# Three stages of a four-stage transformer kernel put into one program

**Profiler page.** How to read it: one execution, slowest core, us unless ns; L and a number is a source line. 1 busy time by engine, 2 the same in 40 slices (tenths; PEclk the granted TensorE clock), 3 DMA queues, 4 the chain that set the end, 5 groups by cost and what they waited for, 6 DMA issues and landing times. The chain is left out here.

```text
span 1005.5 us, 26015 instructions
## 1 busy us (share of the span) xinstructions
PE 821.3 (82%) x8254; PEld 626.8 (62%) x8254; DVE 650.6 (65%) x3029; ACT 578.5 (58%) x1442; POOL 425.4 (42%) x466
## 2 busy tenths in 40 slices
PE   5999999999843999998088899898873299999980
PEld 2566566665632888887055565665553199999980
DVE  3788888888850566565126756566665277787780
ACT  2676777777731465555136544546651168888871
POOL 3435555555551345445300424232334234555554
PEclk8999999999965999999569967879985599999995
DMA  3623232323213243441225301010000487777730
GB/s 98 249 61 98 67 95 68 95 68 84 57 48 90 84 133 103 126 132 46 47 94 161 123 22 43 22 41 27 31 22 31 137 230 211 207 212 206 193 100 0
DMA packets 105698, 99.65 MB, mean 99 GB/s; under 512 B 18021, under 2 KB 82032, under 8 KB 105563
## 3 DMA queue, kind: packets, MB, share of 16 engines
q1 hardware_dynamic: 91371, 72.25, 26.3%
q0 software_dynamic: 11616, 23.87, 6.8%
q10 hardware_dynamic: 2576, 1.87, 0.6%
HBM read 65.60 MB, written 38.60 MB: 104 GB/s over the span
## 5 line engine op out<-in xcount | busy, mean ns | idle before, releaser
L1285 POOL DMA_INDIRECT out<-d_y,d_dest x91 | 88.3, 971 | 84.4 <-ACT d_y L1344 40.5
L625 POOL DMA_INDIRECT scratch_x<-b_x,b_token x80 | 77.7, 971 | 105.6 <-ACT b_x L671 82.8
L535 POOL TENSOR_TENSOR a_prob<-a_prob,a_rinv 128x512 f32<-128x512 f32 x64 | 67.0, 1048 | 118.2 <-DVE a_rinv L494 117.3
L1310 PE MATMUL d_ps_h<-d_xsT,d_w 128*128 128x128 f32 x728 | 98.7, 280 | 0.1
L1320 PE MATMUL d_ps_y<-d_w_mine,d_hT 128*128 128x128 f32 x728 | 96.8, 277 | 0.0
L679 ACT ACTIVATE b_hT<-b_ps_h 128x320 f32<-128x320 f32 x128 | 55.9, 437 | 60.2 <-PE b_ps_h L650 50.0
L1310 PEld LDWEIGHTS d_ps_h<-d_xsT,d_w 128*128 128x128 f32 x728 | 90.1, 195 | 0.6 <-issue 0.4
L1320 PEld LDWEIGHTS d_ps_y<-d_w_mine,d_hT 128*128 128x128 f32 x728 | 89.4, 194 | 0.0
L858 POOL TENSOR_TENSOR c_x<-c_x,c_rescale 128x512 f32<-128x512 f32 x16 | 16.5, 1036 | 158.2 <-DVE c_res L1132 154.9
L865 POOL DMA_INDIRECT scratch_paired<-c_x,c_place x64 | 63.3, 989 | 41.4 <-DVE c_x L1204 24.8
L894 PE MATMUL c_ps_o<-c_v,c_probT 128*128 128x128 f32 x320 | 59.1, 323 | 24.4 <-ACT c_probT L982 23.2
(11 more groups left out here) (244 smaller groups left out, 2019.7 us busy)
## 6 DMA issues: line engine op xcount, KB each, us to landing
d_w<-scratch_w_pairs SPq DMA_DIRECT2D x91, 256.0 KB
b_w<-in_w SPq DMA_DIRECT2D x32, 256.0 KB
d_xs<-scratch_paired SPq DMA_DIRECT2D x91, 65.5 KB
scratch_slots<-a_zeros POOLq DMA_DIRECT2D x8, 650.0 KB, 4.8
b_xs<-scratch_slots SPq DMA_DIRECT2D x16, 325.0 KB, 3.3
a_xT<-in_xT SPq DMA_DIRECT2D x16, 256.0 KB, 4.2
a_kexp<-a_kT SPq DMA_DIRECT2D x128, 32.0 KB
scratch_x<-a_y SPq DMA_DIRECT2D x16, 256.0 KB
```

Source lines behind the costliest of these rows:

```text
L535: nc.gpsimd.tensor_tensor(e, e, rinv[t][:, :].rearrange("p (h a) -> p h a", a=1) .to_broadcast([P, H0, WIN]), ALU.mult).then_inc(sem["a_no ...
L625: pool.indirect_dma_start(dram["x1"], bass.IndirectOffsetOnAxis(token[par][:, t:t + 1], 0), x2[par][:, t, :], None, bounds_check=NT * P - ...
L1285: pool.indirect_dma_start(out_rows, bass.IndirectOffsetOnAxis(dest[m % LATE][:, 0:1], 0), y[m % LATE][:, :], None, bounds_check=NT * P - 1 ...
L1310: last = nc.tensor.matmul(p_h[n % 2][:, P * j:P * j + P], w1[q][:, e, P * k:P * k + P], xsT[n % 2][:, :], start=True, stop=True, skip_grou ...
```

**Starting point.**

| what | value |
|---|---|
| median of 3 runs | 1001.87 us (993.42 to 1006.33) |
| the profiled execution's own time | 1007.13 us |
| its span | 1005.5 us |
| TensorE busy | 821.3 us, 82% |
| VectorE busy | 650.6 us, 65% |
| ScalarE busy | 578.5 us, 58% |
| GpSimd busy | 425.4 us, 42% |
| 476.0 to 504.5 us (b to c): TensorE busy | 0.00 us of 28.5 |
| 773.0 to 800.0 us (c to d): TensorE busy | 1.50 us of 27.0 |
| 800.0 to 976.0 us (d): TensorE busy | 175.86 us of 176.0 |

**Task.**

```python
x = _layernorm(x + _L0_attn_ref(x, ...))   # banded attention, 8 heads
x = _layernorm(x + _L0_ffn_ref(x, ...))    # top-1 of 16 experts, 128 -> 512 -> 128, gelu
x = _layernorm(x + _L1_attn_ref(x, ...))   # causal attention, one head
x = _layernorm(x + _L1_ffn_ref(x, ...))    # top-2 of 8 experts, 128 -> 256 -> 128, silu
```

**Patch.** Stages b, c and d share one block, one set of semaphores and one span of SBUF allocations; each stage still gives its PSUM banks back to the next. The waits at a stage's end move to where the next stage uses the data. The first-weight loads of tiles 0 and 1 come before the wait for the scattered rows. The ring of late buffers in stage d goes from 32 to 24, and its 32 output semaphores become 3, one for each eight tiles.

```diff
@@ -89,13 +89,13 @@
         body(n // UNROLL, n % UNROLL)
 
 
-def phase_attention0(nc, dram, const, sem, ctx):
+def phase_attention0(nc, dram, const, sem, block, ctx, banks):
 
     def sb(name, shape, dt=F32):
         return ctx.enter_context(nc.sbuf_tensor("a_" + name, shape, dt))
 
     def ps(name, shape=(P, 512)):
-        return ctx.enter_context(nc.psum_tensor("a_ps_" + name, list(shape), F32))
+        return banks.enter_context(nc.psum_tensor("a_ps_" + name, list(shape), F32))
 
     wq, wk, wv, wp = (sb(n, [P, C]) for n in ("wq", "wk", "wv", "wp"))
     bqkv = sb("bqkv", [P, 3])
@@ -148,7 +148,6 @@
     p_av, p_pj = p_ap[:, 0:P], p_ap[:, P:P + C]
     eps, ident = const["eps"], const["ident"]
 
-    block = ctx.enter_context(nc.Block())
     x_rows = dram["x"].rearrange("b (t p) c -> b p t c", p=P)
     x1_rows = dram["x1"].rearrange("(b t p) c -> b p t c", p=P, t=TPS)
 
@@ -626,8 +624,6 @@
                                         x2[par][:, t, :], None, bounds_check=NT * P - 1, oob_is_err=False)\
                     .then_inc(sem[f"b_x2_out{par}"], 16)
         turns(pool, body)
-        for par in range(2):
-            pool.wait_ge(sem[f"b_x2_out{par}"], 16 * NCAP * E0 // 2)
 
     @block.tensor
     def _(pe):
@@ -806,6 +801,8 @@
             sp.dma_start(x1[par][:, :, :], x1_rows[b]).then_inc(sem[f"c_x1_in{par}"], 16)
 
         sp.dma_start(x1_var[:, :, :], dram["weight_of"].rearrange("b p t -> p b t")).then_inc(sem["c_x1_var_in"], 16)
+        for par in range(2):
+            sp.wait_ge(sem[f"b_x2_out{par}"], 16 * NCAP * E0 // 2)
         load(0, 0)
         load(1, 1)
         sp.wait_ge(sem["c_zero"], 1)
@@ -865,13 +862,13 @@
                     pool.indirect_dma_start(dram["paired"], bass.IndirectOffsetOnAxis(place[q][:, u:u + 1], 0),
                                             x3[q][:, u, :], None).then_inc(sem[f"c_scatter_out{q}"], 16)
         rows_of(pool, body)
-        for q in range(4):
-            pool.wait_ge(sem[f"c_scatter_out{q}"], 64 * NSEQ // 4)
 
     @block.tensor
     def _(pe):
         pe.wait_ge(sem["c_const_in"], 16)
         pe.wait_ge(sem["c_setup"], 5)
+        pe.wait_ge(sem["b_res"], NCAP * E0)
+        pe.wait_ge(sem["b_gelu"], 2 * (F0 // P) * E0)
 
         def body(it, s):
             t, par = s % TPS, (s // TPS) % 2
@@ -1206,17 +1203,17 @@
         rows_of(dve, body)
 
 
-def phase_pairs(nc, dram, const, sem, ctx):
+def phase_pairs(nc, dram, const, sem, block, ctx, banks):
 
     def sb(name, shape, dt=F32):
         return ctx.enter_context(nc.sbuf_tensor("d_" + name, shape, dt))
 
     def ps(name):
-        return ctx.enter_context(nc.psum_tensor("d_ps_" + name, [P, 512], F32))
+        return banks.enter_context(nc.psum_tensor("d_ps_" + name, [P, 512], F32))
 
     ident, seen, region, address, tile_at = (const[n] for n in ("ident", "seen", "pair_row", "address", "tile_at"))
-    N, IN, LATE, G, FC = PAIR_TILES, 8, 32, 8, F1 // P
-    LEAD, ROUNDS = 32, 6
+    N, IN, LATE, G, FC = PAIR_TILES, 8, 24, 8, F1 // P
+    LEAD, ROUNDS, AHEAD = 32, 6, 2
     ones16 = sb("ones16", [P, P], BF16)
     zeros = sb("zeros", [P, ROWP])
     all_at = sb("all_at", [P, LISTS + 1])
@@ -1261,6 +1257,11 @@
     @block.sync
     def _(sp):
         sp.wait_ge(sem["d_table"], 1)
+        for n in range(AHEAD):
+            at = sp.value_load(tile_code[0:1, n:n + 1], min_val=0, max_val=CODE_MAX)
+            sp.dma_start(w1[n][:, :, :], dram["w1_pairs"][at & 63]).then_inc(sem[f"d_w_in{n}"], 16)
+        for q in range(4):
+            sp.wait_ge(sem[f"c_scatter_out{q}"], 64 * NSEQ // 4)
         for n in range(N):
             q = n % IN
             if n >= IN:
@@ -1271,7 +1272,8 @@
                 sp.wait_ge(sem["d_tails_out"], 16 * NPAIR)
             at = sp.value_load(tile_code[0:1, n:n + 1], min_val=0, max_val=CODE_MAX)
             sp.dma_start(xs[q][:, :], block_rows[at >> 6]).then_inc(sem[f"d_xs_in{q}"], 16)
-            sp.dma_start(w1[q][:, :, :], dram["w1_pairs"][at & 63]).then_inc(sem[f"d_w_in{q}"], 16)
+            if n >= AHEAD:
+                sp.dma_start(w1[q][:, :, :], dram["w1_pairs"][at & 63]).then_inc(sem[f"d_w_in{q}"], 16)
 
     @block.gpsimd
     def _(pool):
@@ -1283,13 +1285,16 @@
             pool.wait_ge(sem["d_y_sb"], m + 1)
             pool.wait_ge(sem["d_dest"], m + 1)
             pool.indirect_dma_start(out_rows, bass.IndirectOffsetOnAxis(dest[m % LATE][:, 0:1], 0), y[m % LATE][:, :], None,
-                                    bounds_check=NT * P - 1, oob_is_err=False).then_inc(sem[f"d_out{m % LATE}"], 16)
-        for q in range(LATE):
-            pool.wait_ge(sem[f"d_out{q}"], 16 * ((N - 1 - q) // LATE + 1))
+                                    bounds_check=NT * P - 1, oob_is_err=False).then_inc(sem[f"d_out{m % LATE // G}"], 16)
+        for q in range(LATE // G):
+            pool.wait_ge(sem[f"d_out{q}"], 16 * sum(m % LATE // G == q for m in range(N)))
 
     @block.tensor
     def _(pe):
         pe.wait_ge(sem["d_ones"], 1)
+        pe.wait_ge(sem["c_seen"], NSEQ)
+        pe.wait_ge(sem["c_place"], NSEQ)
+        pe.wait_ge(sem["c_x3T_sb"], NSEQ)
         nc.tensor.matmul(p_t[:, 0:NPAIR], ones16[:, :], seen[:, :], start=True, stop=True).then_inc(sem["d_count_ps"], 1)
         pe.wait_ge(sem["d_code"], 1)
         nc.tensor.matmul(p_t[0:1, 0:P], code[:, :], ident[:, :], start=True, stop=True).then_inc(sem["d_code_ps"], 1)
@@ -1340,7 +1345,7 @@
             scalars = ln[g % (LATE // G)]
             act.wait_ge(sem["d_shift"], g + 1)
             if m >= LATE:
-                act.wait_ge(sem[f"d_out{q}"], 16 * (m // LATE))
+                act.wait_ge(sem[f"d_out{q // G}"], 16 * G * (m // LATE))
             nc.scalar.activation(y[q][:, :], res[q][:, :], ACT.Identity, bias=scalars[:, 4, j:j + 1], scale=scalars[:, 1, j:j + 1])\
                 .then_inc(sem["d_y_sb"], 1)
 
@@ -1440,7 +1445,7 @@
             if 0 <= n < N:
                 dve.wait_ge(sem[f"d_xs_in{n % IN}"], 16 * (n // IN + 1))
                 if n >= LATE:
-                    dve.wait_ge(sem[f"d_out{n % LATE}"], 16 * (n // LATE))
+                    dve.wait_ge(sem[f"d_out{n % LATE // G}"], 16 * G * (n // LATE))
                 nc.vector.tensor_scalar(dest[n % LATE][:, :], xs[n % IN][:, C:C + 1], 2.0 * NT * P, None, ALU.add)\
                     .then_inc(sem["d_dest"], 1)
             m = n - 1
@@ -1475,7 +1480,7 @@
                             newton(g, i)
 
 
-PHASES = (phase_attention0, phase_experts0, phase_attention1, phase_pairs)
+PHASES = ((phase_attention0,), (phase_experts0, phase_attention1, phase_pairs))
 
 
 class Semaphores(dict):
@@ -1499,10 +1504,13 @@
                  "pair_row": ctx.enter_context(nc.sbuf_tensor("pair_row", [P, TPS, NPAIR], F32)),
                  "address": ctx.enter_context(nc.sbuf_tensor("address", [P, LISTS + 1], F32)),
                  "tile_at": ctx.enter_context(nc.sbuf_tensor("tile_at", [P, 2], F32))}
-        for phase in phases:
+        for together in phases:
             sem = Semaphores(nc)
-            with ExitStack() as of_phase:
-                phase(nc, dram, const, sem, of_phase)
+            with ExitStack() as of_phases:
+                block = of_phases.enter_context(nc.Block())
+                for phase in together:
+                    with ExitStack() as banks:
+                        phase(nc, dram, const, sem, block, of_phases, banks)
 
             nc.clear_and_free_semaphores(list(sem.values()))
             nc.all_engine_barrier()
```

More of the change, by code:

```diff
@@ L558, in _, with phase_experts0 @@
             pool.wait_ge(sem[f"a_scatter_out{q}"], 64 * NSEQ // 2)
-def phase_experts0(nc, dram, const, sem, ctx):
+def phase_experts0(nc, dram, const, sem, block, ctx, banks):
     def sb(name, shape, dt=F32):
@@ L566, in ps @@
     def ps(name):
-        return ctx.enter_context(nc.psum_tensor("b_ps_" + name, [P, 512], F32))
+        return banks.enter_context(nc.psum_tensor("b_ps_" + name, [P, 512], F32))
     FC = F0 // P
@@ L737, in _, with phase_attention1 @@
         turns(dve, body)
-def phase_attention1(nc, dram, const, sem, ctx):
+def phase_attention1(nc, dram, const, sem, block, ctx, banks):
     def sb(name, shape, dt=F32):
@@ L745, in ps @@
     def ps(name):
-        return ctx.enter_context(nc.psum_tensor("c_ps_" + name, [P, 512], F32))
+        return banks.enter_context(nc.psum_tensor("c_ps_" + name, [P, 512], F32))
     ident, eps = const["ident"], const["eps"]
```

**Estimate beforehand.** The prediction took the order of work at the two seams, not any engine, as the limit where the change acts. Its sum was 1001.9 - 9 - 12 + 1 - 1 = 981 us, with a range from 972 to 990.

**Effect.** The edit saved 3.2% of the run time.

The changed kernel took 970.95 us (median of 4 executions, 969.77 to 984.54), and the kernel before, beside it, 1004.1 us (993.42 to 1007.79). The ratio is 0.9683, with a 95% interval of 0.9587 to 0.9778: faster. The profiled execution took 971.23 us with a span of 969.5 us, 36.0 us under the 1005.5 us of the trace before.

The account below looks back on a forecast made before the run.

Parts of the forecast that it names:

- 9 us are saved: Experts to attention: only a scatter's landing (3.2 us) and a row load (3.5 us) remain, so attention starts 9 us earlier.
- 12 us saved: Attention to pairs: plan ready at 779.9 us, second tile's rows leave at about 784.3 instead of 796.33, saving 12 us.
- The loads ahead: Before the pairs: two weight loads issued ahead of the second tile's rows, about 1.1 us each at the issuing engine.
- 1 us for the smaller ring: Pair stage: 24 late buffers freed in groups of eight make every eighth tile's destination wait for an output; costs 1 us.
- The feared way to 993 us: Pair stage: VectorE stalls about 1.5 us at each of nine group boundaries, passed to TensorE; within 2% had chance 0.45.
- 1 us back from fewer final waits: Kernel end: the shorter list of final waits may give back 1 us.

**Why the prediction was right in its direction, and short in its size.**

The forecast was 981 us, 21 us less than before, with faster by over 2% as the likeliest of three outcomes at 0.52. The first measurement was 970.95 us, 1 us below the range of 972 to 990; in twelve further executions the changed kernel took 978.24 us, inside it, against 1001.44 us for the kernel before. Whether the change is worth over 2% stays unsettled: the first ratio was 0.9683, and in the repeat it was 0.986 (0.982 to 0.990), while the medians there give 0.977.

**The main cause is the two drained stage boundaries.** In the kernel before, each stage waited for its scatters to land, cleared its semaphores and met at a barrier before the next stage did anything. Putting the stages into one program shortened the way from the last scatter of the experts to the first multiply of attention from 17.1 to 6.1 us, and that from attention's last rank multiply (the first of the group that gives the counts) to the pairs' first weights multiply from 27.9 to 16.4 us: 22.5 us together. With all four stages apart again and everything else of the change kept, the ratio to the kernel before was 0.9994 (0.9939 to 1.0049). Joining one boundary alone gave a ratio of 0.984 (0.9754 to 0.9926; experts and attention) and of 0.9879 (0.973 to 1.0029, which doesn't exclude 1; attention and pairs).

**"9 us are saved" before attention: too small by 2.** What is left there was summed as a scatter's landing of 3.2 us and a load of 3.5 us. They measured 2.16 us from the issue of the last scatter to that of the load, and 2.77 us to its use. The landing time was taken from the output scatters of another stage, and the load from rows at the other seam; in the changed kernel the experts' own scatters landed 2.2 us after issue in the median.

**"12 us saved" before the pairs: 11.5, by two misses that nearly cancel.** The plan took 5.7 us (749.17 to 754.87), against 5.5 summed. It was set from 774.4, which was read as the end of the counts: that is the end of VectorE's last operation of attention, and the counts were final at 773.91 (their last sum starts at 773.73 and takes 0.18 us). The two early weight loads and the wait behind them took 3.0 us at the issuing engine (756.00 to 759.00) where 2.2 were summed, so the rows of the second tile left 11.0 us sooner than before, and not 12; their load then took 2.79 us and not 3.40.

**The loads ahead: rightly counted as no gain.** The prediction charged them about 2.2 us of issue time. With them put behind the rows again, the rows of the second tile left 1.1 us sooner, but their load took 1.1 us longer, and the distance to the first multiply was the same 16.4 us. Loads of these rows took from 2.77 to 4.41 us in traces with one and the same order, so the order is not shown to be the reason.

**1 us for the smaller ring: about nothing.** The pair stage took 175.5 and 175.8 us with 32 buffers, and 174.8 to 177.1 us in the six traces of kernels with 24. In the changed kernel the wait that it was charged for is this one (waiter, what ended the wait, us in total, times, longest):

```profile
DVE d_dest L1449 <- DMA out<-d_y,d_dest: 1.8, 2, 1.0
```

It occurs at two tiles and costs VectorE 1.8 us; the stage as a whole was 0.7 us longer in that trace. The feared way to 993 us, a stall at nine group boundaries, did not come.

**1 us back from fewer final waits: nothing.** From the last multiply to the end both kernels take 29.7 us. This term and the one for the ring cancel in the sum, so that neither showed in the total.

**The step that failed is one that was not in the sum: attention taken as a constant.** The prediction took the savings at the two boundaries off one median and left the 268 us between them alone, without a reason. In the two traces attention differed by 15.9 us, 70% of what the boundaries gave. Three stretches of the kernel before, from 75 us after attention's first multiply, at the clock of 0.51, then 0.92, then 0.65, with TensorE's busy time and instructions first in the row:

```profile
579.50:594.50 15.00, 15.00 (x49) 9.75 (x50) 10.27 (x56) 6.55 (x19) 5.05 (x5) 0.51 0.12 36
594.50:609.50 15.00, 13.07 (x76) 9.36 (x75) 8.93 (x52) 7.22 (x20) 4.43 (x5) 0.92 0.11 33
609.50:624.50 15.00, 13.72 (x66) 10.31 (x65) 8.44 (x45) 8.32 (x23) 3.61 (x4) 0.65 0.08 26
```

and of the changed kernel, again from 75 us after attention's first multiply:

```profile
570.20:585.20 15.00, 12.50 (x79) 8.66 (x77) 10.12 (x56) 9.55 (x27) 5.05 (x5) 1.00 0.11 35
585.20:600.20 15.00, 12.53 (x80) 8.71 (x79) 10.67 (x58) 9.28 (x27) 5.04 (x5) 1.00 0.12 38
600.20:615.20 15.00, 12.65 (x80) 8.86 (x79) 11.02 (x63) 9.54 (x28) 5.05 (x5) 1.00 0.12 36
```

At the full clock, 2.4 GHz, TensorE gets 79 or 80 multiplies done in 15 us and idles for about 2.4 us of them; at 0.51, nearly all the time at the lower level of 1.2 GHz, it gets 49 done and does not idle: it has become what attention waits for. The Trainium skill ("TensorE: Matmul & The Clock Gate", A second HAM failure mode) tells of a kernel whose frequent short idles between groups of multiplies go with a clock that swings between the two levels. The rows above agree in that attention runs at either level and idles; no run here shows what makes the clock fall.

Whether those 15.9 us belong to the change was tried from four sides. With the short boundary only before attention, attention took 265.2 us; with the long boundary there and the short one behind it, 256.1 us; with the stand of TensorE before attention put back into the changed kernel, 264.3 us; with all four stages apart, 265.3 us. So the length of the stand before attention doesn't set it by itself. Over all executions on one chip (12 of the changed kernel, 23 of the one before) the means are 20.9 us apart, which the 22.5 us of the two boundaries cover without any help from attention (the four programs with the rest of the change kept lie 17.6 us above the changed kernel by the same means), and the kernel before also came down to 985.96 us in one of them. The first measurement had drawn three of its four executions at 970 us: what it showed beyond the boundaries' 22.5 us was, as far as these means tell, the luck of four executions and not something that the change does.

What stays open: why the clock falls where it does. Of eight traces, the three with the pairs in a program of their own have attention at 265 to 268 us, and of the five with attention and pairs in one program four have it at 252 to 256 us and one at 264 us. That is a pattern, but with one trace per kernel, and it may be only a matter of which execution was traced. The four long ones took 1007.13 us in a range of 993 to 1008, 1006.57 in 987 to 1009, 996.63 in 984 to 997 and 998.69 in 985 to 999; of the two traces of the changed kernel, with attention at 251.7 and 256.3 us, one took 971.23 us in 970 to 985 and the other 973.69 in 972 to 987. The means over many executions leave no room for an effect of 16 us; one of 2 or 3 us they don't exclude. In stretches of 15 us the clock, once up, first fell under 0.7 at 75 us into attention in the trace of the kernel before, and at 225 us in that of the changed one. It wasn't tried further.

**What to carry to other kernels.**

Where a multi-stage kernel drains and meets at a barrier between stages, count what the next stage could have done before the last scatter lands (constants, tables, a plan from counts already known): here that was 11 us at each boundary, where the rows of the kernel before had given 9 and 12. Before adding such a term to a median, look at how far a stage with short TensorE idles differs from trace to trace: one whose clock swings can move by 16 us with none of its own instructions changed. Then four executions don't settle a 2% question, and one trace shows one execution, which may be from either end of the range: look at its time before reading a cause from it.

**What the runs showed of the hardware that was not expected.**

- The same attention stage, 1163 or 1164 recorded multiplies, took from 251.7 us (clock 0.89) to 267.6 us (0.83), and TensorE's own busy time moved with it from 207.99 to 224.96 us.
- The load of 128 rows that the pairs' first weights multiply waited for was usable from 2.77 to 4.41 us after its issue, over eight traces. Whether a 256 KB weight load had been issued between the loads of rows doesn't sort them: 2.77, 2.79, 2.86, 3.90 and 4.41 us without one, 3.02, 3.40 and 3.92 us with one.
- After the last scatter was issued, the waiting queue issued its load 2.16 us later in the shared program; across a drain and a barrier the first load of the next stage came 9.7 us after it (487.42 to 497.15).
